# Attention scores of each head in 64 rows of TensorE instead of 128, with the maximum's product between the two transposed ones

**Profile.** One profiled execution on the slowest core, in us unless ns is written; L12 is line 12 of the kernel. 1 busy time (PEld: TensorE's weight loads), 2 busy tenths in 40 slices (PEclk: granted clock), 3 DMA queues, 4 the chain that ended last, 5 costly groups with the idle time before them and its releaser, 6 DMA issues.

```text
span 342.8 us, 14761 instructions
## 1 busy us (share of the span) xinstructions
PE 277.7 (81%) x6274; PEld 170.7 (50%) x6274; DVE 256.3 (75%) x683; ACT 210.0 (61%) x457; POOL 102.5 (30%) x220
## 2 busy tenths in 40 slices
PE   3228899888988899999997878999999887987432
PEld 1103555555655455756664435666666445644221
DVE  4229887997877996787788797777689987563683
ACT  3013377757775777576766767666665756796353
POOL 6828735004440773055305000163301000100100
PEclk9759899999999999999999999999999999999755
DMA  4625976400442094225122500024110000000000
GB/s 134 153 92 149 197 235 188 95 4 2 136 89 62 6 232 97 52 71 121 49 54 94 95 2 2 21 97 94 50 50 5 2 3 16 7 2 3 2 15 17
DMA packets 20375, 23.98 MB, mean 70 GB/s; under 512 B 2358, under 2 KB 17622, under 8 KB 19542
## 3 DMA queue, kind: packets, MB, share of 16 engines
q1 hardware_dynamic: 19484, 22.31, 24.6%
q10 hardware_dynamic: 826, 0.72, 0.7%
HBM read 13.44 MB, written 9.37 MB: 67 GB/s over the span
## 4 chain that ended last, share of the span: by engine, by line
PE 54%; DVE 16%; ACT 11%; issue 9%; DMA 6%; ACTq 1%; POOL 1%; SPq 0%; DVEq 0%; POOLq 0%
PE st L872 19%; PE sm L872 11%; PE pv L926 10%; PE side L872 10%; ACT probs L578 5%; DVE row_max L703 4%; DMA qst<-q_scratch 3%; DVE masked L706 3%; DMA q_scratch<-q_parts 2%; PE side L1015 1%; DVE y L834 1%; ACT k_f L609 1%; ACTq L354 1%; ACT y L669 1%; DMA ctx_sb<-ctxT 1%
## 5 line engine op out<-in xcount | busy, mean ns | idle before, releaser
L578 ACT ACTIVATE probs<-st 128x512 f32<-128x512 f32 x256 | 138.4, 591 | 6.2 <-PE st L872 5.7
L872 PE MATMUL sm<-kst,qst 128*32 128x512 bf16 x1024 | 105.3, 389 | 21.9 <-DMA qst<-q_scratch 14.0
L872 PE MATMUL st<-qst,kst 128*32 128x256 bf16 x2048 | 105.7, 275 | 7.8 <-ACT probs L578 5.5
L703 DVE TENSOR_REDUCE row_max<-sm 128x1 f32<-128x512 f32 x128 | 83.6, 685 | 30.3 <-PE sm L872 28.8
L706 DVE CUSTOM_DVE_ANT_0 masked<-sm,mask_max 128x512 bf16<-128x512 f32 x128 | 85.9, 686 | 26.1 <-PE sm L872 24.8
L872 PEld LDWEIGHTS st<-qst,kst 128*32 128x32 bf16 x2048 | 57.7, 97 | 52.2 <-ACT probs L578 15.0
L926 PE MATMUL pv<-probs,vst 128*32 128x256 f32 x1024 | 79.5, 381 | 0.4 <-ACT probs L578 0.3
L872 PE MATMUL st<-mask_exp,id 128*32 128x512 bf16 x512 | 52.0, 381 | 6.2 <-ACT probs L578 5.8
L872 PEld LDWEIGHTS sm<-kst,qst 128*32 128x32 bf16 x1024 | 30.4, 97 | 35.0 <-DMA qst<-q_scratch 14.6
L545 POOL CAST max_parts<-row_max 128x8 bf16<-128x8 f32 x32 | 7.0, 218 | 108.8 <-DVE row_max L706 82.3
L926 PEld LDWEIGHTS pv<-probs,vst 128*32 128x32 f32 x1024 | 31.2, 109 | 10.9 <-ACT probs L578 1.6
(11 more groups left out here) (121 smaller groups left out, 336.5 us busy)
## 6 DMA issues: line engine op xcount, KB each, us to landing
kst<-k_scratch SPq DMA_DIRECT2D x14, 384.0 KB, 5.5
k_scratch<-k_parts SPq DMA_DIRECT2D x7, 384.0 KB, 2.6
qst<-q_scratch SPq DMA_DIRECT2D x14, 192.0 KB, 5.3
k_scratch<-k_parts SPq DMA_DIRECT2D x7, 256.0 KB, 2.9
q_scratch<-q_parts SPq DMA_DIRECT2D x7, 192.0 KB
k_scratch<-k_parts SPq DMA_DIRECT2D x10, 128.0 KB, 2.8
q_scratch<-q_parts SPq DMA_DIRECT2D x7, 128.0 KB
ctx_sb<-ctxT SPq DMA_DIRECT2D x2, 256.0 KB, 3.0
```

Source lines behind the costliest of these rows:

```text
L578: nc.scalar.activation(probs[step % NP][:, 2 * odd:2 * odd + 2, :], st[half % NST][:, :, :], ACT.Exp, scale=SCALES[layer]).then_inc(exp_do ...
L703: nc.vector.tensor_reduce(m_out, sm[count % 2][:, :], X, ALU.max).then_inc(max_taken, 1)
L872: ins = nc.tensor.matmul(out[c:c + 32], lhsT[:, c:c + 32], rhs, start=start, stop=stop)
```

**Timings so far.**

| | before |
|---|---|
| time, median of 3 | 343.26 us |
| the profiled execution's own time | 344.57 us |
| its span | 342.8 us |
| mean granted TensorE clock | 0.943 |
| TensorE busy (PE) | 277.7 us, 81% |
| weight loads (PEld) | 170.7 us, 50% |
| VectorE (DVE) | 256.3 us, 75% |
| ScalarE (ACT) | 210.0 us, 61% |
| GpSimd (POOL) | 102.5 us, 30% |

**Reference program.**

```python
# layer 0 (scale 128 ** -0.5, no mask), layer 1 (scale 8 ** -0.5, mask, biases)
Q = q @ w_q.T + b_q ; K = k @ w_k.T + b_k ; V = v @ w_v.T + b_v   # 16 heads of 8
scores = jnp.einsum('bhqd,bhkd->bhqk', Q, K) / np.sqrt(D_K).astype(np.float32)
scores = jnp.where(mask == 0, -jnp.inf, scores)
attn = jax.nn.softmax(scores, axis=-1)
out = jnp.einsum('bhqk,bhkd->bhqd', attn, V)
return out.transpose(0, 2, 1, 3).reshape(b, -1, D_MODEL) @ w_o.T + b_o
```

**Modification.** A head's q and k now lie in the same 64 rows (rows 0 to 49 or 64 to 113 with the two rows of the maximum), heads 4i and 4i+1 in the lower half and 4i+2 and 4i+3 in the upper. `qst` is half as large, has no zeros, and needs neither memset nor zero DMAs. Products name only those rows. In a half step the transposed products use one half of the rows and the maximum's product, issued between them, uses the other. The mask product runs from 64 rows, with a second copy of the mask in which the halves are swapped. The rows of the maxima are written with two DMAs for each unit. Jobs that fell in odd half steps are put in the next even one, and the transpose of the maxima comes half a step earlier.

```diff
 def schedule():
     def add(step, *task):
-        at.setdefault(round(2 * step), []).append(task)
+        half = round(2 * step)
+        at.setdefault(half + half % 2 if task[0] in JOBS else half, []).append(task)
...
-        add(KT * (u + 1) - LEAD / 2 + 2.5, "max_t", u, 0)
+        add(KT * (u + 1) - LEAD / 2 + 2, "max_t", u, 0)
...
+    add(18, "swap_mask", 0, 0)
...
-        qst = [sb(f"qst{i}", [128, H, S], bf16) for i in range(SLOTS)]
+        qst = [sb(f"qst{i}", [128, H // 2, S], bf16) for i in range(SLOTS)]
...
+def max_tile(m):
+    return m // HG, 2 * (1 - m % 2) + m // 2 % 2
...
+                    elif kind == "swap_mask":
+                        sp.wait_ge(mask_set, 2)
+                        for upper in range(2):
+                            sp.dma_start(mask_exp[64 * upper:64 * upper + 64, 1, :, 0, :],
+                                         mask_exp[64 - 64 * upper:128 - 64 * upper, 0, :, 0, :]).then_inc(mask_swapped, 16)
...
-                        sp.dma_start(qst[k // NJ % SLOTS][row:row + 2, HG * j:HG * j + HG, :],
-                                     max_rows[k % 2][:, :]).then_inc(max_placed[k % 2], 16)
+                        for upper in range(2):
+                            sp.dma_start(qst[k // NJ % SLOTS][64 * upper + PARTS:64 * upper + ROWS, 2 * j:2 * j + 2, :],
+                                         max_rows[k % 2][HG * upper:HG * upper + HG, :]).then_inc(max_placed[k % 2], 16)
...
-            nc.gpsimd.memset(qst[0][:, :, :].rearrange("p h c -> p (h c)").bitcast(f32), 0.0).then_inc(slot_set[0], 1)
...
-            def scores_t(n):
+            def scores_t(n, g):
...
+                u, rows = step // KT, slice(64 * odd, 64 * odd + ROWS)
+                if g == 0:
...
+                        half_rows = slice(64 * odd, 64 * odd + 64)
+                        for c in range(4):
+                            col = 64 * odd + 32 * (c % 2)
+                            nc.tensor.matmul(st[n % NST][32 * c:32 * c + 32, :, :], id16[half_rows, col:col + 32],
+                                             mask_exp[half_rows, int(c // 2 != odd), kt, :, :].broadcast_to([64, 2, S]),
+                                             start=True, stop=False)
+                ins = grouped(st[n % NST][:, g, :], kst[k % SLOTS][rows, 2 * j + g, 128 * kt:128 * kt + 128],
+                              qst[k % SLOTS][rows, 2 * j + g, :], start=layer == 0, stop=layer == 0 or g == 1)
...
+                t, g = max_tile(m)
+                rows = slice(64 * (g // 2), 64 * (g // 2) + PARTS)
+                grouped(sm[count % 2][:, :], qst[k % SLOTS][rows, 2 * j + g % 2, 128 * t:128 * t + 128],
+                        kst[k % SLOTS][rows, 2 * j + g % 2, :], start=True, stop=True).then_inc(sm_filled, 1)
...
             for half in range(FIRST, LAST + 1):
-                if 0 <= half + 2 < 2 * STEPS:
-                    scores_t(half + 2)
-                count = half + LEAD
+                n, count = half + 2, half + LEAD
+                if 0 <= n < 2 * STEPS:
+                    scores_t(n, 0)
                 if 0 <= count < 8 * UNITS:
                     scores(count // 8, count % 8)
+                if 0 <= n < 2 * STEPS:
+                    scores_t(n, 1)
```

More of the change, by code:

```diff
@@ L30 @@
 LEAD = 24
-CLEARS = 5
+CLEARS = 3
+PARTS = 6 * DH
+ROWS = PARTS + 2
 SLOTS = 3
@@ L34 @@
 PER_BLOCK = NJ * KT
-KQ_READ = [192 if k < EXPANDED else 64 if k < SLOTS else 96 for k in range(NB)]
-SLOT_SET = (2, CLEARS - 1, CLEARS - 1)
+KQ_READ = [192 if k < EXPANDED else 64 for k in range(NB)]
+SLOT_SET = (1, CLEARS - 1, CLEARS - 1)
 WO = HG * (DH + 1)
@@ L40 @@
 NP = 4
+def max_tile(m):
+    return m // HG, 2 * (1 - m % 2) + m // 2 % 2
+JOBS = ("proj_k", "x_t", "proj_q", "proj_v", "out_t", "heads_t", "proj_o", "xq_t", "spread_scale", "up",
+        "hid_t", "hq_t", "down", "max_t", "weight_mean")
 def schedule():
@@ L48, in add @@
     def add(step, *task):
-        at.setdefault(round(2 * step), []).append(task)
-    for piece in range(4):
+        half = round(2 * step)
+        at.setdefault(half + half % 2 if task[0] in JOBS else half, []).append(task)
+    for piece in range(2):
         add(-24, "clear", 1, piece)
-    add(-20.5, "clear", 0, 4)
-    add(-13, "clear", 1, 4)
-    for piece, step in enumerate((-7.5, -6.5, -5, -4, -3)):
+    add(-20.5, "clear", 0, 2)
+    add(-13, "clear", 1, 2)
+    for piece, step in enumerate((-7.5, -6.5, -5)):
         add(step, "clear", 2, piece)
@@ L155 @@
 ORDER = [task for half in range(FIRST, LAST + 1) for task in TASKS.get(half, [])]
-JOBS = ("proj_k", "x_t", "proj_q", "proj_v", "out_t", "heads_t", "proj_o", "xq_t", "spread_scale", "up",
-        "hid_t", "hq_t", "down", "max_t", "weight_mean")
 JOB = {task: n for n, task in enumerate(t for t in ORDER if t[0] in JOBS)}
@@ L201, in build @@
         first_row = sb("first_row", [128, 128])
-        zeros16 = sb("zeros16", [H, S], bf16)
         neghalf = sb("neghalf", [128, QT])
@@ L210, in build @@
         kst = [sb(f"kst{i}", [128, H // 2, SK], bf16) for i in range(SLOTS)]
-        qst = [sb(f"qst{i}", [128, H, S], bf16) for i in range(SLOTS)]
+        qst = [sb(f"qst{i}", [128, H // 2, S], bf16) for i in range(SLOTS)]
         vst = [sb(f"vst{i}", [128, KT, H, 32]) for i in range(SLOTS)]
         mask_max = sb("mask_max", [128, QT, SK])
-        mask_exp = sb("mask_exp", [128, KT, 1, S], bf16)
+        mask_exp = sb("mask_exp", [128, 2, KT, 1, S], bf16)
         masked = sb("masked", [128, 2, SK], bf16)
@@ L223, in build @@
         row_max = [sb(f"row_max{i}", [128, QT, HG]) for i in range(2)]
-        max_parts = [sb(f"max_parts{i}", [128, QT, 2, HG], bf16) for i in range(2)]
+        max_parts = [sb(f"max_parts{i}", [128, QT, 2, 2, 2], bf16) for i in range(2)]
         max_rows = [sb(f"max_rows{i}", [2 * HG, S], bf16) for i in range(2)]
@@ L284, in build @@
         stored = sem("stored")
-        id_set, ones_set, zeros16_set, hid_set = (
-            sem(n) for n in ("id_set", "ones_set", "zeros16_set", "hid_set"))
+        id_set, ones_set, hid_set = (sem(n) for n in ("id_set", "ones_set", "hid_set"))
         slot_set = [sem(f"slot_set{i}") for i in range(SLOTS)]
@@ L309, in build @@
         ffn0_added, bo_added = sem("ffn0_added"), sem("bo_added")
-        mask_set = sem("mask_set")
+        mask_set, mask_swapped = sem("mask_set"), sem("mask_swapped")
         w_summed, w_mean_set, w_quant = sem("w_summed"), sem("w_mean_set"), sem("w_quant")
@@ L340, in move_q @@
         def move_q(eng, k):
-            eng.wait_ge(slot_set[k], SLOT_SET[k])
             for part in range(3):
@@ L353, in move_q @@
                     of_heads = q_scratch[k, part].rearrange("(d h) c -> d h c", d=DH)[:, heads, :]
-                    eng.dma_start(qst[k][row:row + DH * n, heads, :],
+                    eng.dma_start(qst[k][row:row + DH * n, :, :],
                                   of_heads.unsqueeze(0).broadcast_to([n, DH, 8, S])).then_inc(kq_read[k], 16)
@@ L442, in _ @@
                             sp.wait_ge(st_filled, 2 * PER_BLOCK * (old + 1))
[L443 to L448, removed]
                         sp.wait_ge(q_written, 48 * (NTH[("write_q", k, 0)] + 1))
@@ L451, in _ @@
                             heads = slice(8 * upper, 8 * upper + 8)
-                            sp.dma_start(qst[k % SLOTS][64 * upper:64 * upper + 48, heads, :],
+                            sp.dma_start(qst[k % SLOTS][64 * upper:64 * upper + PARTS, :, :],
                                          q_scratch[k].rearrange("p (d h) c -> (p d) h c", d=DH)[:, heads, :]).then_inc(kq_read[k], 16)
@@ L457, in _ @@
                         wait_emptied(sp, task)
-                        row = 64 * (HG * j // 8) + 6 * DH
-                        sp.dma_start(qst[k // NJ % SLOTS][row:row + 2, HG * j:HG * j + HG, :],
-                                     max_rows[k % 2][:, :]).then_inc(max_placed[k % 2], 16)
+                        for upper in range(2):
+                            sp.dma_start(qst[k // NJ % SLOTS][64 * upper + PARTS:64 * upper + ROWS, 2 * j:2 * j + 2, :],
+                                         max_rows[k % 2][HG * upper:HG * upper + HG, :]).then_inc(max_placed[k % 2], 16)
                     elif kind == "store":
@@ L491, in _ @@
             pool.wait_ge(ones_set, 4)
-            nc.gpsimd.memset(qst[0][:, :, :].rearrange("p h c -> p (h c)").bitcast(f32), 0.0).then_inc(slot_set[0], 1)
-            nc.gpsimd.memset(zeros16[:, :], 0.0).then_inc(zeros16_set, 1)
             def clear_v(slot):
@@ L505, in clear @@
                     clear_v(slot)
-                elif piece < 2:
+                else:
                     flat = kst[slot][:, :, :].rearrange("p h c -> p (h c)").bitcast(f32)
                     nc.gpsimd.memset(flat[:, 1024 * piece:1024 * piece + 1024], MINUS_ONES).then_inc(slot_set[slot], 1)
-                else:
-                    flat = qst[slot][:, :, :].rearrange("p h c -> p (h c)").bitcast(f32)
```

(48 more changed lines are left out.)

**Outcome.** The edit cost 2.9% of the run time.

The kernel after takes 353.99 us (median of 4 runs, 351.73 to 357.26) against 342.87 us before (342.19 to 345.0): a ratio of 1.0291, 95% interval 1.0211 to 1.0371. Ratios leave disturbed runs out, so they need not equal the quotient of the medians. The prediction was 315 us.

What follows compares the result with a forecast made beforehand. TensorE was taken as the nearest bound, with VectorE close. Keeping 0.24 of 0.43 us per step over 116 steps gives 28 us; with a little from startup, 343.3 - 28 is about 315 us, range 300 to 332.

Steps and rivals of the forecast that it cites:

- the overlap: In each half step the maximum's product streams beside the transposed products in the other rows, its 0.21 us hidden behind 0.22.
- the mask product would hide nothing: In a half step the mask product stays as long as before and shares its rows with the transposed products.
- 0.43 us per step: TensorE's saving per step if the maximum's product, 0.21 us, disappears behind 0.22 us of the transposed products.
- the way to the other side: Halves don't stream together; crowded jobs, earlier maxima transpose and doubled small DMAs add about 0.05 us per step: 349 us; slower 0.07.
- TensorE as the bound: In the middle of the run TensorE is the nearest bound, busy 38.3 of 40 us, VectorE 31.3, ScalarE 27.1.
- A share kept of about half the saving: Per step, about 0.24 of TensorE's 0.43 us is kept, as VectorE's 1.71 us is near TensorE's 1.7: a 1.94 us step.

**Why the prediction was wrong.**

The prediction said 315 us: that the products in the two halves of the rows would stream together, that TensorE would save 0.43 us in each of 116 steps, some 50 us, and that about 0.24 us a step of it would last. Measured were 354.0 us against 342.9.

- **The main cause.** Two costs come with the split, and neither is in the sum. Between 64-row and 128-row products TensorE's stream has a gap; in the run these gaps add up to 31.0 us of its time. Put alone into the kernel before (one product in each step over 64 rows, which leaves out half of the positions there), such changes made it 11.6 us slower, 356.4 against 344.9. Gathering the jobs (projections, transposes and feed-forward products) in the half steps that hold a product with V costs 12.3 us when put alone into the kernel before, 357.2 against 344.9, with no product changed. Against these 24 us stands the overlap. With the maximum's product put into the same half of the rows as the products around it, the changed kernel took 373.0 us in place of 354.0 (17.5 us by the ratios to the kernel before); that took away only about half of the overlap, and what all of it is worth was not measured. The changed kernel lost 10 to 11 us, so the costs measured alone leave part of the loss unexplained. In the trace the half clock, which added 13.0 us to TensorE's streaming, is the largest of what is left, and it was not isolated.
- **The overlap: right, and forecast too small within a step.** The prediction said that the mask product would hide nothing. In the trace the maximum's product starts 0.02 us after the mask product, and the next mask product starts beside the transposed products of the half step before: 0.25 us from mask to mask, where it was 0.65. The Trainium skill, page "TensorEngine Tiling (Array Packing)", section Key Properties, says that different tiles can load weights and multiply in parallel; the trace agrees, for eight tiles of 64 rows by 32 columns.
- **The change of row count: missing from the sum.** The step of the prediction that failed is "0.43 us per step" as TensorE's saving. Streaming fell by 45.4 us counted at the full clock, near the forecast 50, but the half clock took 13.0 us of it back and the gaps at the changes 31.0, so 1.4 us were left. Products with V, transposes and projections still use 128 rows, and every step goes there and back. Where nothing else is waited for, one such pair costs 0.24 us in a layer 1 step of the changed kernel: 0.10 us on the way to 128 rows and 0.14 on the way back. The same section of the Trainium skill says that changing the tiling mode, not just the tile, drains the engine; the trace agrees, with these two gaps. Where nothing waits, a layer 1 step fell from 1.73 to 1.36 us.
- **The places of the jobs: named, but sized far too small.** They were in the way to the other side, with doubled small DMAs, at 0.05 us of wait per step, 6 us in all, and only for the case without overlap. They cost 12.3 us. TensorE's order is fixed, and the score buffers hold two tiles for VectorE and three for ScalarE; with two or three jobs and the product with V in one half step, the other engines run dry and then TensorE waits for them. The waits show it (VectorE's for score products grew from 53.6 to 61.7 us, TensorE's for the exponential from 8.9 to 16.1 us), and so does a second run: issuing the products with V in pairs took away 26 pairs of changes and still made the changed kernel 7.4 us slower. With the jobs put back, the changed kernel came to 1.4% above the kernel before (interval 0.5 to 2.3%) in place of 2.9% (2.1 to 3.7%), so in the changed kernel itself it isn't clear that the places cost anything net; the jobs in odd half steps then add 46 pairs of changes.
- **TensorE as the bound: half right.** It was busy 38.3 of 40 us in the stretch that was read, but over the whole stretch with exponentials it streamed 227.1 of 272.8 us and stood idle in the other 45.9. That idle time did not shrink with the shorter products; beside the gaps at the changes it grew to 53.5 us. A share kept of about half the saving was taken with no row behind it.
- **The clock: not thought of.** Between 60 and 318 us the kernel before never left the full clock; the changed one spent 25.5 us at half of it, 1.2 in place of 2.4 GHz, and in all half clock added 13.0 us to TensorE's streaming. Repeating some products around those stretches brought 8.4 us of them back to the full clock, but took 358.3 us in all and from the first exponential to the last it left 30.7 of 32.8 us at half clock, so it is no remedy and no test. What the dips cost the kernel stays open.

**What to carry to other kernels.**

Before splitting products into halves of the rows, count how often the stream goes between split and whole products, and price each pair of changes (here 0.20 to 0.24 us where nothing else is waited for). By that price the split should pay where long runs of products share a row count; no run here tests it, but with a whole-array product in every step it did not. In a kernel with a fixed order and buffers two or three deep, where work is put counts as much as how much there is: moving the jobs cost the kernel before 12.3 us, as much as a pair of changes in every step. And put each part of a mixed change alone into the kernel before; here two parts of 12 us each hid behind one name. A run that is to remove an effect should be checked for it in its trace: the one meant to take the overlap away kept about half of it.

**What was not expected of the hardware.**

- A product overtook another. The program issues the transposed product of the first head ahead of the maximum's product, but in the trace the maximum's product starts at 154.28 us, 0.02 us after the mask product, and the transposed one at 154.48, when its half of the rows is free. The Trainium skill, page "TensorE: Matmul & The Clock Gate", section Part 3 (Packing small matmuls), says that matmuls start and end strictly in program order; this trace differs for tiles in different halves of the rows.
- Across a change of the row count no weights are loaded ahead. Weight loads in the kernel after, around the product with V:

```profile
155.05 0.16 PEld L936 LDWEIGHTS pv<-probs,vst 128*32 128x32 f32 x8 [0.21 <-issue]
155.62 0.10 PEld L903 LDWEIGHTS st<-mask_exp,id 64*32 64x32 bf16 x4 [0.41 <-ACT probs L581]
```

  They start together with their products; over all changes of this trace the median distance is under 0.01 us. In the kernel before, those of the product with V start 0.21 us ahead of it:

```profile
152.21 0.35 PEld L926 LDWEIGHTS pv<-probs,vst 128*32 128x32 f32 x8
...
152.42 0.62 PE L926 MATMUL pv<-probs,vst 128*32 128x256 f32 x8
```

- The clock dips came with score products in 64 rows: between 60 and 318 us the five kernels that have them spent 17.1 to 58.0 us at half clock, the three without 0 to 3.4 us (in one of these the mask product or the product with V uses 64 rows once in each step). Busy time by engine and granted clock between 60 and 318 us, for the kernel before with the jobs moved and then for the kernel after with the maximum's product in the same half of the rows:

```profile
60.00:318.00 258.00, 225.81 (x5274) 143.22 (x5274) 199.69 (x557) 168.00 (x368) 64.41 (x148) 0.99 0.23 55
```

```profile
60.00:318.00 258.00, 236.62 (x5034) 102.53 (x5030) 193.02 (x535) 160.46 (x349) 66.25 (x150) 0.89 0.24 60
```

  The second has TensorE busy for longer, and yet a clock of 0.89 against 0.99. But part of that is because it ran at half clock: counted at the full clock it streamed 204.4 us of 301.4, the first 226.7 of 285.1. Whether the 64 rows or the smaller amount of streaming goes with the lower clock was not tested.
